# Attention sums on VectorE from loaded rows, and one native fp32 tile per head

**Trace summary.** One profiled execution on the slowest core, in us unless ns is written; L12 is line 12 of the kernel. 1 busy time (PEld: TensorE's weight loads), 2 busy tenths in 40 slices (PEclk: granted clock), 3 DMA queues, 4 the chain that ended last, 5 costly groups with the idle time before them and its releaser, 6 DMA issues.

```text
span 662.6 us, 9642 instructions
## 1 busy us (share of the span) xinstructions
PE 636.5 (96%) x3671; PEld 543.2 (82%) x3671; DVE 531.9 (80%) x492; ACT 422.2 (64%) x344; POOL 7.6 (1%) x17
## 2 busy tenths in 40 slices
PE   7887999999989999999999999999999999999997
PEld 5676899999977888888888888888888887995664
DVE  6986887777778988888898898888888985666764
ACT  6754777775655867677766777676777661361463
POOL 1000000000000000000000000000000000010000
PEclk9997999999999999999999999999999999999899
DMA  9998566686385799999999999999999995565000
GB/s 351 416 428 339 192 265 261 273 321 231 138 338 221 290 376 346 373 369 355 366 361 371 370 352 366 369 354 365 372 341 379 354 399 216 186 235 196 1 1 25
DMA packets 20766, 196.49 MB, mean 297 GB/s; under 512 B 2565, under 2 KB 2949, under 8 KB 6154
## 3 DMA queue, kind: packets, MB, share of 16 engines
q1 hardware_dynamic: 20746, 196.21, 76.9%
HBM read 195.80 MB, written 0.39 MB: 296 GB/s over the span
## 4 chain that ended last, share of the span: by engine, by line
PE 74%; DVE 13%; ACT 7%; issue 3%; DMA 2%; POOL 0%; SPq 0%; ACTq 0%
PE ps L1184 19%; PE ps L1186 19%; PE ps L1185 19%; ACT whi L432 4%; DVE wlo L732 4%; DVE wlo L790 3%; PE ps L1496 3%; DMA raw<-stream_d 2%; PE ps L1292 2%; PE ps L1431 2%; PE ps L1603 2%; PE ps L1611 1%; PE ps L1620 1%; PE ps L1239 1%; PE ps L1303 1%
## 5 line engine op out<-in xcount | busy, mean ns | idle before, releaser
L732 DVE TENSOR_TENSOR wlo<-raw,whi 128x3072 fp32r<-128x3072 f32 (+1 forms) x107 | 352.5, 3296 | 57.5 <-ACT whi L432 56.9
L432 ACT ACTIVATE whi<-raw 128x3072 fp32r<-128x3072 f32 (+1 forms) x107 | 291.3, 2725 | 58.4 <-PE ps L1186 58.4
L1184 PE MATMUL ps<-whi,xTh 128*128 128x512 f32 (+2 forms) x470 | 182.8, 389 | 4.0 <-DVE wlo L732 1.7
L1185 PE MATMUL ps<-wlo,xTh 128*128 128x512 f32 (+2 forms) x470 | 178.0, 379 | 0.0
L1186 PE MATMUL ps<-whi,xTl 128*128 128x512 f32 (+2 forms) x470 | 178.0, 379 | 0.0
L1184 PEld LDWEIGHTS ps<-whi,xTh 128*128 128x128 f32 x470 | 88.4, 188 | 21.5 <-DVE wlo L732 2.4
L1184 PE MATMUL ps<-whi,oTh 128*128 128x384 f32 x304 | 103.5, 340 | 2.5 <-DVE oTl L892 2.0
L1186 PEld LDWEIGHTS ps<-whi,xTl 128*128 128x128 f32 x470 | 88.2, 188 | 18.1
L1185 PE MATMUL ps<-wlo,oTh 128*128 128x384 f32 x304 | 102.1, 336 | 0.0
L1186 PE MATMUL ps<-whi,oTl 128*128 128x384 f32 x304 | 102.1, 336 | 0.0
L1185 PEld LDWEIGHTS ps<-wlo,xTh 128*128 128x128 f32 x470 | 88.3, 188 | 15.3
(11 more groups left out here) (264 smaller groups left out, 542.6 us busy)
## 6 DMA issues: line engine op xcount, KB each, us to landing
raw<-stream_d SPq DMA_DIRECT2D x111, 1536.0 KB, 8.3
raw<-stream_d SPq DMA_DIRECT2D x18, 768.0 KB, 12.1
raw<-stream_d SPq DMA_DIRECT2D x1, 1472.5 KB, 6.2
raw<-stream_d SPq DMA_DIRECT2D x1, 1280.0 KB, 7.1
qkv<-w_d SPq DMA_DIRECT2D x1, 1024.0 KB, 7.8
pa<-ga_d SPq DMA_DIRECT2D x1, 512.0 KB, 8.7
qkv<-wsm_d SPq DMA_DIRECT2D x1, 512.0 KB, 9.5
xres<-x_in_d SPq DMA_DIRECT2D x1, 384.0 KB, 2.9
```

The costliest lines, as they stand in the source:

```text
L432: nc.scalar.activation(whi[:, k % S, 0:n], raw[:, k % R, 0:n], ACT.Copy).then_inc(hi_ready, 1)
L732: V.tensor_tensor(wlo[:, k % S, 0:n], raw[:, k % R, 0:n], whi[:, k % S, 0:n].bitcast(F32), ALU.subtract).then_inc(lo_ready, 1)
L1184: mm(out, sh, wh, start=first, stop=False, skip_group_check=shared)
L1185: mm(out, sh, wl, start=False, stop=False, skip_group_check=shared)
```

**Timings so far.**

| what | value |
|---|---|
| median of 3 runs | 662.32 us (662.0 to 663.42) |
| the profiled execution's own time | 664.53 us |
| its span | 662.6 us |
| PE busy | 636.5 us (96%) |
| DVE busy | 531.9 us (80%) |
| ACT busy | 422.2 us (64%) |
| chain that ended last | PE 74%, DVE 13%, ACT 7%, issue 3%, DMA 2% |
| DMA | 196.49 MB, mean 297 GB/s |

**Reference program.**

```python
def gat_conv(x, src, dst, W, a_src, a_dst, b, heads, out_ch):
    h = (x @ W).reshape(n, heads, out_ch)
    alpha_src = jnp.einsum('nhc,hc->nh', h, a_src)
    alpha_dst = jnp.einsum('nhc,hc->nh', h, a_dst)
    e = jax.nn.leaky_relu(alpha_src[src] + alpha_dst[dst], NEG_SLOPE)
    ...                                   # softmax over the edges of a node
    out = jax.ops.segment_sum(h[src] * alpha[:, :, None], dst, num_segments=n)
    return out.reshape(n, heads * out_ch) + b
...
h = gat_conv(x, src, dst, W1, a_src1, a_dst1, b1, H1, D)    # H1 = 8, D = 768
h = jax.nn.elu(h)
out = gat_conv(h, src, dst, W2, a_src2, a_dst2, b2, 1, D)
```

**Patch.** For the heads 2 to 7, TensorE no longer transposes h nor multiplies it with the attention vectors, and ScalarE no longer copies the transposes. Instead the two attention vectors of a head are loaded as rows, repeated on all partitions (2 x 384 KB a head), and VectorE multiplies h by each row with the sum taken in the same instruction. The last of the six tiles of a head's second product is multiplied in native fp32 straight from `raw`, so `hi` and `lo` of that chunk take 2304 columns (`WHOLE`) in place of 3072, and its buffer comes free when TensorE has used it, no longer when `lo` is done. The rows of the second attention layer come by the same buffers.

```diff
+WHOLE = 3 * D
...
+        a_rows = ((hTs[:], gqm[:]), (pa[:, 0:D], wkb))
+        oT5 = qkv[:, D:D + P]
...
+            for c in range(R, 15):
+                if c == 14:
+                    sp.wait_ge(al_out, 2)
+                    load_rows(2, 0)
...
+            with sp.Fori(3, H0 - 1, 2) as h:
                 for k in range(R):
...
+                    c = 3 * h + (6 + k)
+                    if k % 3 == 2:
+                        sp.wait_ge(row_free, h + (k // 3 - 2))
+                        load_rows(h + k // 3, 1 - k // 3)
+                        sp.wait_ge(used, 3 * h + (6 + k - R + 1))
+                    else:
+                        sp.wait_ge(lo_ready, 3 * h + (6 + k - R + 1))
+                    load(c, 15 + k)
...
-                nc.scalar.activation(oTh[:], yb[:], ACT.Copy, bias=-1.0).then_inc(oTh_ready, 1)
+                if not split:
+                    nc.scalar.activation(oTh[:, 0:5 * P], yb[:, 0:5 * P], ACT.Copy, bias=-1.0)
+                    nc.scalar.activation(oT5, yb[:, 5 * P:D], ACT.Copy, bias=-1.0).then_inc(oTh_ready, 1)
+                else:
+                    nc.scalar.activation(oTh[:], yb[:], ACT.Copy, bias=-1.0).then_inc(oTh_ready, 1)
...
-                hi(c + 2, k + 2, land(k + 2))
+                hi(c + 2, k + 2, land(k + 2), n=WHOLE)
...
-                hT_copy(h)
...
+            def alpha_rows(h, d, landed_rows):
+
+                dve.wait_ge(h_copied, 2 * h + 2)
+                dve.wait_ge(row_in[d], landed_rows)
+                src_row, dst_row = a_rows[d]
+                V.scalar_tensor_tensor(xn[:], hsb[:, d, :], 1.0, dst_row, ALU.mult, ALU.mult, accum_out=al[:, 1:2])
+                dve.wait_ge(elu_ready, h)
+                V.scalar_tensor_tensor(eb[:], hsb[:, d, :], 1.0, src_row, ALU.mult, ALU.mult,
+                                       accum_out=al[:, 0:1]).then_inc(row_free, 1)
+                dve.wait_ge(row_free, h)
+                dve.wait_ge(E_out, h)
+                V.tensor_scalar(dg, ident[:], al[:, 0:1], None, ALU.mult).then_inc(diag_ready, 1)
...
-                lo(c + 2, k + 2)
+                lo(c + 2, k + 2, n=WHOLE)
...
-                alpha_diag(h)
-                o_lo(h)
+                alpha_rows(h, d, rows)
+                o_lo(h, split)
...
                 A_transpose(h)
-                h_transpose(h, d)
                 ready(c + 2)
                 down((5, 6), k + 2, 0, (2,), oTh, oTl)
                 aggregate(h - 1, 1 - d)
-                down((5, 6), k + 2, D, (3, 4, 5), oTh, oTl).then_inc(used, 1)
-                alphas(h)
+                down((5, 6), k + 2, D, (3, 4), oTh, oTl)
+                for half in range(2):
+                    ins = mm(ps[:, 5 + half, 0:HALF], oT5, raw[:, (k + 2) % R, WHOLE + half * HALF:WHOLE + (half + 1) * HALF],
+                             start=False, stop=False)
+                ins.then_inc(used, 1)
```

More of the change, by code:

```diff
@@ L79, in landed_at, with build @@
     return 16 * (c // R + 1)
-def build(nc, x_d, src_d, dst_d, stream_d, small_d, wqb_d, wk_d, a2b_d, ga_d, brow_d, wsm_d, w13_d, out_d):
+def build(nc, x_d, src_d, dst_d, stream_d, small_d, wqb_d, wk_d, rows_d, ga_d, brow_d, wsm_d, w13_d, out_d):
     with ExitStack() as ctx:
@@ L198, in build @@
         brow_in = sem("brow_in")
-        as2_in = sem("as2_in")
-        ad2_in = sem("ad2_in")
+        row_in = [sem("row_in_even"), sem("row_in_odd")]
+        row_free = sem("row_free")
         ga_in = sem("ga_in")
@@ L351, in _, with load_rows @@
             sp.dma_start(brow[64:65, :], brow_d[4:5, :]).then_inc(brow_in, 16)
-            for c in range(R, 9):
+            def load_rows(h, p):
+                at = h - 2 if isinstance(h, int) else bass.ds(h - 2, 1)
+                for i in range(2):
+                    row = rows_d[at, :, i * D:(i + 1) * D]
+                    sp.dma_start(a_rows[p][i], row if isinstance(h, int) else row.rearrange("a p n -> (a p) n")).then_inc(row_in[p], 16)
+            for c in range(R, 15):
+                if c == 14:
+                    sp.wait_ge(al_out, 2)
+                    load_rows(2, 0)
                 sp.wait_ge(lo_ready, c - R + 1)
                 load_halves(c) if c in HALVED else load(c, c)
-            with sp.Fori(9, TAIL0, R) as c:
+            with sp.Fori(3, H0 - 1, 2) as h:
                 for k in range(R):
-                    sp.wait_ge(lo_ready, c + (k - R + 1))
-                    load(c + k, 9 + k)
-            for c in range(TAIL0, 34):
[L360 to L364, removed]
+                    c = 3 * h + (6 + k)
[6 more added lines that the diff above has]
+                    load(c, 15 + k)
+            for c in range(TAIL0, 34):
+                if c in (29, 32):
+                    h = (c - 8) // 3
+                    sp.wait_ge(row_free, h - 2)
+                    load_rows(h, h % 2)
+                    sp.wait_ge(used, c - R + 1)
+                else:
+                    sp.wait_ge(lo_ready, c - R + 1)
                 load(c, c)
@@ L425, in _, with hi @@
         def _(act):
-            def hi(c, k, land, need=None):
-                n = chunk_len(k)
+            def hi(c, k, land, need=None, n=None):
+                n = n or chunk_len(k)
                 act.wait_ge(landed[k % R], land)
@@ L487, in elu_exp, with o_hi @@
                 nc.scalar.activation(yb[:].rearrange("p (a n) -> p a n", a=2), y, ACT.Relu).then_inc(y_ready, 1)
-            def o_hi(n, free, s=used):
+            def o_hi(n, free, s=used, split=True):
                 act.wait_ge(elu_ready, n)
                 wait(act, s, free)
-                nc.scalar.activation(oTh[:], yb[:], ACT.Copy, bias=-1.0).then_inc(oTh_ready, 1)
+                if not split:
+                    nc.scalar.activation(oTh[:, 0:5 * P], yb[:, 0:5 * P], ACT.Copy, bias=-1.0)
+                    nc.scalar.activation(oT5, yb[:, 5 * P:D], ACT.Copy, bias=-1.0).then_inc(oTh_ready, 1)
+                else:
+                    nc.scalar.activation(oTh[:], yb[:], ACT.Copy, bias=-1.0).then_inc(oTh_ready, 1)
             halves2 = (slice(0, SLOT // 2), slice(SLOT // 2, SLOT))
@@ L543, in _, with step @@
             elu_exp(1)
-            o_hi(1, 0)
-            def step(h, c, d, k, land, last=False):
-                hi(c + 2, k + 2, land(k + 2))
+            o_hi(1, 0, split=False)
+            def step(h, c, d, k, land, last=False, split=False):
+                hi(c + 2, k + 2, land(k + 2), n=WHOLE)
                 h_copy(h, d, 0, used, c + 1)
@@ L555, in step @@
                     hi(c + 4, k + 4, land(k + 4))
-                hT_copy(h)
                 elu_exp(h)
-                o_hi(h, c + 3)
+                o_hi(h, c + 3, split=split)
                 if last:
@@ L565, in _ @@
             for h in (H0 - 2, H0 - 1):
-                step(h, 3 * h + 3, h % 2, 3 * h + 3, landed_at, last=h == H0 - 1)
+                step(h, 3 * h + 3, h % 2, 3 * h + 3, landed_at, last=h == H0 - 1, split=h == H0 - 1)
             act.wait_ge(mix_pe, 7)
@@ L727, in _, with lo @@
             V = nc.vector
-            def lo(c, k):
-                n = chunk_len(k)
+            def lo(c, k, n=None):
+                n = n or chunk_len(k)
                 dve.wait_ge(hi_ready, c + 1)
@@ L887, in elu, with o_lo @@
                 V.scalar_tensor_tensor(yb[:], eb[:], 1.0, yb[:], ALU.min, ALU.add).then_inc(elu_ready, 1)
-            def o_lo(n):
+            def o_lo(n, split=True):
+                w = D if split else 5 * P
                 dve.wait_ge(oTh_ready, n)
-                V.scalar_tensor_tensor(oTl[:], yb[:], -1.0, oTh[:].bitcast(F32), ALU.add, ALU.subtract).then_inc(oTl_ready, 1)
+                V.scalar_tensor_tensor(oTl[:, 0:w], yb[:, 0:w], -1.0, oTh[:, 0:w].bitcast(F32), ALU.add,
+                                       ALU.subtract).then_inc(oTl_ready, 1)
+            V.memset(al[:, 2:3], 0.0).then_inc(row_free, 1)
             alpha_diag(0)
@@ L906, in _, with step @@
             elu(1)
-            o_lo(1)
+            o_lo(1, split=False)
             alpha_diag(1)
-            def step(h, c, d, k, last=False):
-                lo(c + 2, k + 2)
+            def step(h, c, d, k, rows, last=False, split=False):
+                lo(c + 2, k + 2, n=WHOLE)
                 scores(h, ps[:, 4, P:2 * P], zt1, al[:, 1:2])
@@ L919, in step @@
                 elu(h)
-                alpha_diag(h)
-                o_lo(h)
-            per = 2 * (2 + 2 + 1)
+                alpha_rows(h, d, rows)
+                o_lo(h, split)
+            per = 2 * (2 + 2)
             k0 = ch.k
@@ L927, in _ @@
                 for d in range(2):
-                    step(h + d, 3 * h + (3 + 3 * d), d, 9 + 3 * d)
+                    step(h + d, 3 * h + (3 + 3 * d), d, 9 + 3 * d, 16 * h)
                 assert ch.k == per
@@ L931, in _ @@
             for h in (H0 - 2, H0 - 1):
-                step(h, 3 * h + 3, h % 2, 3 * h + 3, last=h == H0 - 1)
```

(13 more changed lines are left out.)

**After the run.** New time over old: 0.9837, so faster.

The kernel after takes 652.59 us (median of four, 651.91 to 654.2) against 662.87 us for the kernel before. The ratio of the times is 0.9837, with a 95% interval of 0.9813 to 0.986, so the gain lies between about 9.3 and 12.4 us.

What follows compares the result with a forecast made beforehand. The prediction took TensorE to bound the steps before (about 17.3 us) and VectorE after (near 16 us). Six steps saving about 1.35 us each gave 662.3 - 8.1 = 654.2 us, range 652.0 to 657.0.

Steps and rivals of the forecast that it cites:

- TensorE loses about 1.9 us a step net: Steps of heads 2 to 7: attention products (1.48 us) and six transposes (about 0.7) go, native tile replaces rounded passes.
- the 1.33 us put down for it: TensorE, each step: four records of a native product pair, 0.33 us apart, against 1.0 us for six rounded passes dropped.
- the two sums would cost little: VectorE, activation to next remainder: two row sums of 0.95 us each fall into a 3.57 us gap spent awaiting ScalarE.
- 0.4 had been put down: VectorE, activation's end to next remainder: 3.57 us becomes about 3.1 to 3.2 us, counted as 0.4 us saved a step.
- VectorE would become the limit, near 16 us a step: Steps of heads 2 to 7: VectorE saves about 1.35 us, less than TensorE's 1.9, so VectorE sets the step.
- the saving of VectorE's loop: VectorE, each step: 0.84 us from the third chunk's remainder, 0.4 from the gap, a little more; about 1.35 us.
- a little more: VectorE, each step: a small extra saving where the softmax comes earlier, within the total of about 1.35 us.
- six steps of 1.35 us: Heads 2 to 7: the saving a step over six steps, 8.1 us, expected to reach the kernel's end.
- The strongest way to a slower kernel: Row loads queue behind the late-freed third buffer; at 320 GB/s transfers exceed 17 us a step, ending near 665; slower 0.03.

**Why the prediction came out right, and where its sum was too small.**

The main cause of the gain: in the steps of heads 2 to 7 TensorE set the pace at 17.34 us a step, and the change takes the six transposes of h and the attention products off it (about 2.15 us) and gives it the native tile (about 0.3 us more than the rounded passes it replaces). The step fell by 1.86 us, to 15.48. With the sums moved to VectorE but all six tiles left rounded, the step fell to 16.81 us and the kernel was faster by 0.94%; with the native tile alone and the sums left on TensorE, the step rose to 17.60 us and the time did not move measurably. So the work taken from TensorE is the source, but not all of the gain by itself: alone it gave 0.53 us a step, since VectorE and ScalarE then set the pace. The native tile pays only with it: it costs 0.26 us a step where TensorE sets the pace, and is worth 1.33 us (16.81 to 15.48) where VectorE and ScalarE do, because it cuts VectorE's remainder of the third chunk from 3.36 to 2.56 us and ScalarE's rounding of it from 2.76 to 2.11 us.

Point by point:

- That TensorE loses about 1.9 us a step net was right: the measured 1.86 us is that, with its wait for VectorE's weights all but unchanged (0.38 us before, 0.40 after). The native tile was priced from two native products elsewhere in the kernel, whose four records start 0.33 us apart, and its own four records come about 0.32 us apart, so the 1.33 us put down for it held. The Trainium skill says in "FP8 and Floating Point Precision", section "TensorE Precision Notes", that true fp32 takes four passes through the array. The trace agrees: a native product of 384 columns takes 0.67 us (two records of 0.33), a rounded pass of the same width 0.17 us (starts at 120.62, 120.79 and 120.97 in one group of passes).
- That the two sums would cost little, since they fall into a gap in which VectorE waited for ScalarE, was right. The gap also held a wait of 1.02 us for the attention products, which the forecast did not name, but the wait for ScalarE, 1.29 us, ended last. The sums take 0.95 us each, the price that the activation of the same width had; the read of the accumulator behind the first, 0.08 us, did not hold up the second, which starts 0.88 us after the first as the first does 0.87 us after the activation. From the activation to the next remainder the time fell by 0.55 us in spite of them; 0.4 had been put down.
- That VectorE would become the limit, near 16 us a step, was half right. With the native products left out altogether the step stayed at 15.46 us, so the loop of VectorE and ScalarE does hold it there; with the third chunk narrowed once more it stayed at 15.48 us, so TensorE holds it too. The two loops stand level.
- The term that was mis-sized is the saving of VectorE's loop, 1.35 us a step by the forecast and 1.85 us measured. Its parts: 0.79 us in the remainder (0.84 forecast), 0.55 us in the gap (0.4 forecast), and 0.51 us in the wait for the softmax, for which the forecast had only "a little more", about 0.1. That wait stood on ScalarE behind a copy that waited for TensorE; it shrank from 0.97 to 0.47 us as that copy's wait for TensorE fell from 1.70 to 0.38 us. The forecast left nearly all of it standing as part of VectorE's loop, but half of it was TensorE's delay showing on VectorE.
- The sum, six steps of 1.35 us, gave 8.1 us and 654.2 us. In the trace the five steps up to head 7 save 7.96 us (1.86 in each of the last four, 0.54 in the first), the last head with its hand-over 2.44 us, and the start 1.14 us. Of the start's share 0.60 us had come by the activation of the first head (64.74 and 64.14 us), where the two traces differ in TensorE's clock; how much of that the change itself makes is not shown. The other 0.54 us lie between there and the remainder of head 2's third chunk, where ScalarE's rounding takes 2.12 us in place of 2.75. The rest of the kernel gives nothing back: 491.11 and 491.05 us. The measured 652.59 us lies within the range, near its low end, and that is partly luck: the gain was 10.3 us, and from the 662.3 us that the forecast started from it would have ended at 652.0, the very edge of the range.
- The strongest way to a slower kernel, transfers that keep up with no more than 320 GB/s, did not come about: they moved 358 GB/s in these steps with no engine waiting for one.

**What to carry to other kernels.**

Before pricing a wait as an engine's own time, follow it to the engine that ends it: a wait of VectorE for ScalarE that itself stood behind TensorE shrank from 0.97 to 0.47 us when TensorE got faster, and the saving counted in full. Work can go from a full engine to one that is almost as full if it fits into the second one's waits, and here it paid in full only together with a cut on the second engine: moving the sums alone gave 0.53 us a step, the native tile alone cost 0.26, both gave 1.86. When two loops stand level, shortening either alone gives nothing: of the step of 15.48 us, 15.46 were left with 1.33 us taken off TensorE, and 15.48 with 0.8 us taken off VectorE.

**What the runs showed of the hardware.**

The start of the kernel differs between the traces by TensorE's clock, and not only by the change. In the kernel before TensorE had been idle for 3.79 us ahead of a transpose at 56.5 us, and the clock granted in the windows from 56.00 on was half (stretch and length in us, busy us of PE, PEld, DVE, ACT and POOL, granted clock, DMA share, GB/s):

```profile
56.00:58.00 2.00, 1.51 (x3) 0.95 (x4) 0.43 (x3) 2.00 (x2) 0.00 (x0) 0.50 1.03 399
58.00:60.50 2.50, 2.50 (x9) 1.74 (x8) 2.50 (x1) 0.37 (x2) 0.00 (x0) 0.50 0.83 354
```

With the native tile alone, whose work up to there is the same, the idle time at that place was 2.24 us and the clock stayed whole; in the kernel after it was 2.23 us, and the clock stayed whole as well. The windows with the native tile alone:

```profile
56.00:58.00 2.00, 1.32 (x5) 0.74 (x5) 0.55 (x4) 2.00 (x1) 0.00 (x0) 1.00 1.05 430
58.00:60.50 2.50, 2.36 (x20) 2.06 (x20) 2.35 (x1) 1.42 (x5) 0.00 (x0) 1.00 0.85 359
```

The length of the idle time alone does not settle it. In the kernel after without the native products it was 2.24 us at this place too, and the clock fell to half from 58.00 on, when TensorE was at work again:

```profile
58.00:60.50 2.50, 2.50 (x7) 1.44 (x6) 1.48 (x1) 1.42 (x3) 0.00 (x0) 0.50 0.00 0
```

Nor did the other two traces go without a stretch at half the clock: theirs lay earlier (0.50 at 46 to 48 us with the native tile alone, and at 48 to 50 us in the kernel after).

0.50 is the level of 1.2 GHz and 1.00 that of 2.4 GHz; the pair of sums over all rows in this place took 2.77 us at the lower and 1.46 us at the upper level. The Trainium skill, "TensorE: Matmul & The Clock Gate", section "What's actually happening", knows these two levels and the fall after idle time. The trace agrees with the levels, and both falls shown here came during or just after idle time; of two idle times of 2.24 us one was followed by a fall and the other was not. About 1.9 us of the start of the kernel before hang on this (the activation of the first head began at 64.74 us, and with the native tile alone at 62.85), so a gain of a few microseconds read from a single pair of spans can hold as much that is no effect of the change.
